# Three places for context chunks, keys ahead of values, and a late rounding of the next stage in a cross-attention kernel

## What was changed

Chunks and their parts have three places in turn instead of two, and are loaded and split three ahead. K 2 comes ahead of V 1 and so on, so that each V but the first stands one place later. Eight score units, where there were seven, are computed before the third of the 32 steps, and the others are spaced wider. ACT rounds the next stage's weights and its first three chunks in steps 20 to 28 (before: weights and two chunks in steps 4 to 10), and POOL makes their rests. The last factor step (F 8) and the normalising move: F 8 of a stage follows V 0 of the next one, just ahead of rb, and the fold comes three projections after rb. Queries are stored to DRAM by two transfers (before: 12) and loaded by six (before: one), besides the mask row.

```diff
--- before.py
+++ after.py
+CS = 3
...
-SCORES_AT = {3: 7, **{5 + 2 * n: 8 + n for n in range(8)}}
-EXP_AT = {3: 6, 5: 7, **{7 + 2 * n: 8 + n for n in range(8)}}
-FACTORS_AT = {23: 0, 24: 1, 25: 2, 26: 3, 27: 4, 28: 5, 29: 6, 30: 7, 31: 8}
-
-SPLIT_W_AT = {4: 0, 6: 1}
-SPLIT_C_AT = {8: 0, 10: 1}
-LOAD_C_AT = {14: 2, 16: 3}
+SCORES_AT = {4: 8, 6: 9, 9: 10, 11: 11, 14: 12, 16: 13, 19: 14, 21: 15}
+EXP_AT = {6: 8, 8: 9, 11: 10, 13: 11, 16: 12, 18: 13, 21: 14, 23: 15}
+FACTORS_AT = {24: 0, 25: 1, 26: 2, 27: 3, 28: 4, 29: 5, 30: 6, 31: 7}
+
+SPLIT_W_AT = {20: 0, 24: 1}
+SPLIT_C_AT = {22: 0, 26: 1, 28: 2}
+
+LOAD_C_AT = {27: 3, 30: 4, 31: 5}
...
-    q_dram = nc.dram_tensor("q_stack", [3 * HD, IC, HPC, TOK], F32, kind="Internal").ap()
+    q_dram = nc.dram_tensor("q_parts", [2, P, IC, TOK], F32, kind="Internal").ap()
...
-        craw = sb("craw", [P, 2, IC, CK], F32, att)
-        c_hi = sb("c_hi", [P, 2, IC, CK], F32R, att)
-        c_lo = sb("c_lo", [P, 2, IC, CK], F32R, att)
+        craw = sb("craw", [P, CS, IC, CK], F32, att)
+        c_hi = sb("c_hi", [P, CS, IC, CK], F32R, att)
+        c_lo = sb("c_lo", [P, CS, IC, CK], F32R, att)
...
-        QST = 2 * 16
-        QSTORED = 3 * HPC * 16
+        QST = (3 * OC + 1) * 16
+        QSTORED = 2 * 16
...
         def order(s):
             ends = [("rb", s), ("normalise", s), ("fold", s)]
-            out = [("K", 0)]
+
             if s == 0:
-                out += [("V", 0), ("x", 0), ("K", 1), ("q", 0), ("V", 1), ("q", 1), ("K", 2), ("split_q", 0),
-                        ("V", 2), ("split_q", 1)]
+                out = [("K", 0), ("V", 0), ("x", 0), ("K", 1), ("q", 0), ("K", 2), ("q", 1), ("split_q", 0), ("V", 1),
+                       ("split_q", 1)]
             else:
-                out += [("V", 0), ("rb", s - 1), ("K", 1), ("normalise", s - 1), ("V", 1), ("fold", s - 1),
-                        ("K", 2), ("V", 2)]
-            out += [("K", 3), ("V", 3), ("K", 4), ("V", 4), ("S", 0), ("E", 0), ("K", 5), ("S", 1), ("E", 1),
-                    ("V", 5), ("S", 2), ("E", 2), ("K", 6), ("S", 3), ("E", 3), ("K", 7), ("S", 4), ("E", 4),
-                    ("V", 6), ("S", 5), ("E", 5), ("A", 0), ("A", 1), ("V", 7), ("S", 6), ("O", 0)]
+                out = [("K", 0), ("V", 0), ("F", (s - 1, 8)), ("rb", s - 1), ("normalise", s - 1), ("K", 1), ("K", 2),
+                       ("V", 1), ("fold", s - 1)]
+            out += [("K", 3), ("V", 2), ("K", 4), ("V", 3), ("S", 0), ("E", 0), ("K", 5), ("S", 1), ("E", 1),
+                    ("V", 4), ("S", 2), ("E", 2), ("K", 6), ("S", 3), ("E", 3), ("K", 7), ("S", 4), ("E", 4),
+                    ("V", 5), ("S", 5), ("E", 5), ("V", 6), ("S", 6), ("A", 0), ("A", 1), ("E", 6),
+                    ("V", 7), ("S", 7), ("E", 7), ("O", 0), ("O", 1)]
             for g in range(2, STAGE_STEPS):
                 at_end = (g - LAG) % GSTEPS == GSTEPS - 1
-                products = [("O", g - LAG)] if g > LAG else []
+                products = [("O", g - LAG)] if g - LAG > 1 else []
                 out += products * at_end + [("A", g)]
-                for what, at in (("S", SCORES_AT), ("E", EXP_AT), ("F", FACTORS_AT)):
+                for what, at in (("S", SCORES_AT), ("E", EXP_AT)):
                     out += [(what, at[g])] if g in at else []
+                out += [("F", (s, FACTORS_AT[g]))] if g in FACTORS_AT else []
                 if s + 1 < STAGES:
                     for what, at in (("W", SPLIT_W_AT), ("C", SPLIT_C_AT), ("load", LOAD_C_AT)):
                         out += [(what, at[g])] if g in at else []
                 out += products * (not at_end)
             out += [("O", g) for g in range(STAGE_STEPS - LAG, STAGE_STEPS)]
-            return out + (ends if s + 1 == STAGES else [])
+            return out + ([("F", (s, 8))] + ends if s + 1 == STAGES else [])
+
+        def slot(s, c):
+
+            return (s * NCH + c) % CS
+
+        def act_splits(s, c):
+
+            return s * NCH + c + 1
...
+                sp.dma_start(craw[:, 2], ctxT[0, 2]).then_inc(craw_in[2], 16)
+                sp.wait_ge(mask_made, 5)
+                sp.dma_start(mask_dram, f32(mask_r)).then_inc(mask_stored, 16)
...
             def store_queries():
-                sp.wait_ge(mask_made, 5)
-                sp.dma_start(mask_dram, f32(mask_r)).then_inc(mask_stored, 16)
                 sp.wait_ge(q_lo_out, 2)
-                for g in range(HPC):
-                    for n, part in enumerate((q_hi, q_hi, q_lo)):
-                        sp.dma_start(q_dram[n * HD:(n + 1) * HD, :, g, :],
-                                     part[g * HD:(g + 1) * HD]).then_inc(q_stored, 16)
+                for n, part in enumerate((q_hi, q_lo)):
+                    sp.dma_start(q_dram[n], part).then_inc(q_stored, 16)
                 sp.wait_ge(mask_stored, 16)
                 sp.wait_ge(q_stored, QSTORED)
             def load_queries(s):
                 b, half = s // 2, s % 2
-                sp.dma_start(f32(qst[0:3 * HD, :, :, :]).rearrange("p o g t -> p (o g) t"),
-                             q_dram[:, half * OC:(half + 1) * OC, :, b * T:(b + 1) * T].rearrange(
-                                 "p o g t -> p (o g) t")).then_inc(q_stacked, 16)
+                for o in range(OC):
+                    for n, part in enumerate((0, 0, 1)):
+                        sp.dma_start(f32(qst[n * HD:(n + 1) * HD, o, :, :]),
+                                     q_dram[part, :, half * OC + o, b * T:(b + 1) * T].rearrange(
+                                         "(g r) t -> r g t", g=HPC)).then_inc(q_stacked, 16)
...
+            def rest_c(s, c):
+                n = slot(s, c)
+                pool.wait_ge(c_hi_made, act_splits(s, c))
+                nc.gpsimd.tensor_tensor(c_lo[:, n], craw[:, n], f32(c_hi[:, n]), ALU.subtract).then_inc(c_made[c], 1)
+
+            def rest_w(s, n):
+                pool.wait_ge(w_hi_made, 2 * s + n + 1)
+                nc.gpsimd.tensor_tensor(w_lo[:, n], wraw[:, n], f32(w_hi[:, n]), ALU.subtract).then_inc(w_made, 1)
...
-                    if what == "V" and s == 0 and n in (0, 1):
-                        split_c(s, n + 2)
+                    if what == "V" and s == 0 and n == 0:
+                        rest_c(0, CS)
                     elif what == "W":
-                        pool.wait_ge(w_hi_made, 2 * s + 3 + n)
-                        nc.gpsimd.tensor_tensor(w_lo[:, n], wraw[:, n], f32(w_hi[:, n]), ALU.subtract).then_inc(w_made, 1)
+                        rest_w(s + 1, n)
                     elif what == "C":
-                        split_c(s + 1, n)
+                        rest_c(s + 1, n)
...
-            split_c(0, 1)
+            for c in range(1, CS):
+                rest_c(0, c)
...
+                last = s * NCH + c - CS
+                wait_chunk(act, last // NCH, last % NCH)
+                act.dma_start(craw[:, slot(s, c)], ctxT[s // 2, c]).then_inc(craw_in[slot(s, c)], 16)
...
+                n = slot(s, c)
+                act.wait_ge(craw_in[n], 16 * ((s * NCH + c) // CS + 1))
+                if s > 0 or c >= CS:
+                    act.wait_ge(v_mm, s * NCH + c - CS + 1)
+                nc.scalar.copy(c_hi[:, n], craw[:, n]).then_inc(c_hi_made, 1)
...
-                        if n + 2 < NCH:
-                            if n >= 2 or s == 0:
-                                load_c(s, n + 2)
+                        if n + CS < NCH:
+                            if n >= CS or s == 0:
+                                load_c(s, n + CS)
                         elif not last:
-                            load_c(s + 1, n + 2 - NCH)
+                            load_c(s + 1, n + CS - NCH)
                         if n == 1 and not last:
                             load_w(s + 1)
...
-                        if n + 2 < NCH:
-                            split_c(s, n + 2)
+                        if n + CS < NCH:
+                            split_c(s, n + CS)
...
                         values_out(s, n)
-                        if n + 2 < NCH and (s > 0 or n >= 2):
-                            split_c(s, n + 2)
+                        if n + CS < NCH and (s > 0 or n > 0):
+                            split_c(s, n + CS)
...
-                        factors(s, n)
+                        factors(*n)
...
-    nc = bacc.Bacc("TRN2", target_bir_lowering=False, num_devices=1)
+    nc = bacc.Bacc("TRN2", target_bir_lowering=False, num_devices=1, dynamic_dma_scratch_size=1024)
```

More of the change, by code:

```diff
@@ L224, in perceiver_kernel @@
         wraw_in = [sem("wraw_in_k"), sem("wraw_in_v")]
-        craw_in = [sem("craw_in_0"), sem("craw_in_1")]
+        craw_in = [sem(f"craw_in_{n}") for n in range(CS)]
         w_hi_made, w_made = sem("w_hi_made"), sem("w_made")
@@ L432, in _ @@
         def _(pool):
-            def split_c(s, c):
-                pool.wait_ge(c_hi_made, s * NCH + c + 1)
```

(23 more changed lines are left out.)

## What the kernel has to compute

```python
q = _split_heads(x @ wq.T + bq) / np.sqrt(HEAD_DIM)
k = _split_heads(memory @ wk.T + bk)
v = _split_heads(memory @ wv.T + bv)
logit = jnp.einsum('bhqd,bhkd->bhqk', q, k)
logit = jnp.where(m, -jnp.inf, logit)
weights = jax.nn.softmax(logit, axis=-1)
out = jnp.einsum('bhqk,bhkd->bhqd', weights, v)
...
return out @ wo.T + bo
```

## Where the time went without the edit

| | |
|---|---|
| time, median of 3 runs | 648.7 us (648.11 to 650.16) |
| the profiled execution | 648.41 us, span 646.3 us, granted clock 0.973 |
| PE busy | 592.6 us (92%) |
| DVE busy | 425.0 us (66%) |
| ACT busy | 315.0 us (49%) |
| POOL busy | 49.8 us (8%) |
| chain that ended last | PE 72%, DVE 13%, ACT 5%, DMA 3%, SPq 2% |

### Its profile

One profiled execution on the slowest core, in us unless ns is written; L12 is line 12 of the kernel. 1 busy time (PEld: TensorE's weight loads), 2 busy tenths in 40 slices (PEclk: granted clock), 3 DMA queues, 4 the chain that ended last, 5 costly groups with the idle time before them and its releaser, 6 DMA issues.

```text
span 646.3 us, 10715 instructions
## 1 busy us (share of the span) xinstructions
PE 592.6 (92%) x4206; PEld 540.2 (84%) x4206; DVE 425.0 (66%) x645; ACT 315.0 (49%) x555; POOL 49.8 (8%) x44
## 2 busy tenths in 40 slices
PE   3994979999889999899999899789979999999998
PEld 3994968999878999789999899476739899999996
DVE  6562778667679576779566799453555677666652
ACT  3222489412589314499314498136415555555531
POOL 4200041000041000050000000001300000000000
PEclk9996999999999999989999999888998999999999
DMA  6858923076913178903068740573003345445500
GB/s 228 240 167 177 216 46 94 2 220 177 233 23 94 39 191 195 228 1 95 1 171 200 188 160 2 203 285 118 1 0 132 136 158 211 171 181 187 191 1 32
DMA packets 35780, 87.21 MB, mean 135 GB/s; under 512 B 5229, under 2 KB 13933, under 8 KB 31480
## 3 DMA queue, kind: packets, MB, share of 16 engines
q1 hardware_dynamic: 27194, 66.71, 35.2%
q10 hardware_dynamic: 8544, 19.93, 10.2%
HBM read 59.33 MB, written 2.11 MB: 95 GB/s over the span
## 4 chain that ended last, share of the span: by engine, by line
PE 72%; DVE 13%; ACT 5%; issue 3%; DMA 3%; SPq 2%; ACTq 0%; DVEq 0%
PE TP L498 27%; PE O L498 9%; PE S L498 8%; PE O L626 6%; PE S L504 6%; PE TP L611 6%; PE S L585 3%; DVE nmx L1066 3%; DVE pt L1159 3%; ACT prob L898 2%; ACT pt L884 2%; PE TP L504 2%; DVE pt L1111 1%; PE S L702 1%; DMA kst<-pt 1%
## 5 line engine op out<-in xcount | busy, mean ns | idle before, releaser
L1159 DVE TENSOR_TENSOR pt<-TP,pt 128x512 fp32r<-128x512 f32 x128 | 84.6, 683 | 25.8 <-ACT pt L884 25.8
L898 ACT ACTIVATE prob<-S,nmx 128x1024 f32<-128x1024 f32 x64 | 72.1, 1127 | 55.5 <-DVE nmx L1066 55.5
L626 PE MATMUL O<-pt,v_pk 128*128 128x256 f32 x512 | 86.3, 297 | 7.0 <-DVE pt L1159 6.6
L498 PE MATMUL TP<-c_hi,w_hi 128*128 128x256 f32 x256 | 75.5, 295 | 10.6 <-DVE c_lo L1029 10.6
L1066 DVE TENSOR_REDUCE nmx<-S 128x1 f32<-128x1024 f32 x64 | 77.7, 1214 | 7.9 <-PE S L585 7.9
L626 PEld LDWEIGHTS O<-pt,v_pk 128*128 128x128 f32 x512 | 70.5, 192 | 14.5 <-DVE pt L1159 10.4
L884 ACT CAST pt<-TP 128x512 fp32r<-128x512 f32 x128 | 72.9, 594 | 15.9 <-PE TP L611 9.9
L611 PE MATMUL TP<-ident,prob 128*128 128x128 f32 x512 | 76.8, 280 | 2.0 <-DVE v_pk L1124 1.4
L498 PE MATMUL TP<-c_lo,w_hi 128*128 128x256 f32 x256 | 73.8, 288 | 0.0
L498 PE MATMUL TP<-c_hi,w_lo 128*128 128x256 f32 x256 | 73.7, 288 | 0.0
L611 PEld LDWEIGHTS TP<-ident,prob 128*128 128x128 f32 x512 | 60.6, 144 | 5.4 <-DVE v_pk L1124 2.4
(11 more groups left out here) (161 smaller groups left out, 1249.9 us busy)
## 6 DMA issues: line engine op xcount, KB each, us to landing
eraw<-w SPq DMA_DIRECT2D x27, 1024.0 KB, 4.8
kst<-pt SPq DMA_DIRECT2D x192, 128.0 KB, 3.5
craw<-ctxT ACTq DMA_DIRECT2D x30, 512.0 KB, 3.7
wraw<-xwT ACTq DMA_DIRECT2D x8, 512.0 KB, 5.3
q_stack<-prob SPq DMA_DIRECT2D x12, 128.0 KB, 3.1
qst<-q_stack SPq DMA_DIRECT2D x4, 384.0 KB
craw<-ctxT SPq DMA_DIRECT2D x2, 512.0 KB, 6.3
prob<-xwT SPq DMA_DIRECT2D x1, 1024.0 KB, 9.0
```

The costliest lines, as they stand in the source:

```text
L498: mm = nc.tensor.matmul(out_ap, l, r, start=(ic == 0 and n == 0), stop=(ic == IC - 1 and n == 2))
L626: mm = nc.tensor.matmul(O[:, at:at + 2 * P], v_pk[:, kt, 2 * p:2 * p + 2, :, :].rearrange("p h n d -> p (h n d)"), pt_part(g, part)[:, pc] ...
L898: nc.scalar.activation(home(h), S[:, 2 * (u % 2):2 * (u % 2) + 2, :].rearrange("p n k -> p (n k)"), ACT.Exp, bias=nmx[one], accum_out=den[ ...
L1159: nc.vector.tensor_tensor(pt_part(n, 1), TP[:, n % TB, :], f32(pt_part(n, 0)), ALU.subtract).then_inc(pt_out, 1)
```

## Timing with the edit

The edit cost 2.1% of the run time.

The changed kernel took 663.4 us (median of four runs, 662.2 to 666.6) against 648.4 us before; the ratio is 1.0213, with a 95% interval of 1.0174 to 1.0251. The prediction was 645 us with an upper bound of 650.5.

What follows compares the result with a forecast made beforehand. The prediction took the stages as bound by PE, busy 88.65 of 94.80 us in stage 1, with its work unchanged. Terms -6 -3 -3 -1.5 +10 = -3.5 gave 645.0 us, range 638.5 to 650.5.

Steps and rivals of the forecast that it cites:

- F 8 at rb: Start of the next stage: PE stands still about 3.3 us at rb, in three stages, +10 us.
- Late splits: Splits moved to steps 20 to 28, beside few exponentials: 2 of about 2.6 us back in three stages, -6 us.
- Query stores: Stage 0: two store issues instead of twelve, five more loads, shorten PE's 9.5 us wait for stacked keys, -3 us.
- Fold waits: Fold's wait for normalising, about 1 us a stage, goes three times with K 1, K 2 and V 1 between, -3 us.
- small waits: PE's small waits: wider spacing of scores and later values take off about 1.5 us.
- The strongest way to a slower kernel: Late splits merely move the 2.6 us stall, 7.5 us of gains remain: about 651 us; slower by over 0.3%: 0.15.

## Looking back

### Why the prediction was wrong

**Why the kernel got slower.** The last step of the softmax factors, F 8 (0.42 us on DVE), now stands behind the output of V 0 (the next stage's first value projection) and the split of a chunk in DVE's order, while PE needs it as soon as V 0 ends, for the broadcast of the factors (rb). PE stands still 3.2 us in each of three stages, 9.6 us, and in two of them then runs for a while at a lower granted clock. With F 8 alone put back where it was, the changed kernel took 648.45 us (ratio 0.9966 to the kernel before) instead of 663.4 (1.0213). With F 8 alone moved in the kernel before, it took 666.4 us (ratio 1.0242). The move is enough for the whole loss, and all of it goes away with it.

**Which step of the forecast failed.** The forecast (645 us) set gains of 13.5 us against a loss of 10 us at rb. The loss was seen and its mechanism right; it was sized too small. The gains are what failed: without the loss the kernel gained about 2 us. The largest wrong step is the 6 us that moving the splits late was to give back.

**F 8 at rb, forecast +10 us.** The mechanism and the stall were right: 9.6 us. The term left out what follows. The forecast held that PE's work stays the same, so that only its idle time can change; but PE's busy time changed with the clock (269.3 us over the three stages, against 265.5 with F 8 back). After the stall the granted clock was 0.88 over 14 us instead of 1.00 in stages 1 and 2, a mean of stretches at 1.2 GHz and at 2.4, and rb and the three projections behind it took 12.22 us instead of 10.43 in stage 1. The three stages together became 13.4 us shorter once F 8 was back (100.57, 100.52 and 95.33 us against 95.56, 95.57 and 91.88). That is 3.8 us beyond the stalls, 3.6 of it in the two stages in which the clock fell. In stage 3 the same stall left the granted clock at 1.00. Where F 8 alone was moved in the kernel before, the clock fell further: rb took 3.5 to 3.8 us in all three stages, against 1.79 without a stall. That an idle TensorE drops to 1.2 GHz is what the Trainium skill, "TensorE: Matmul & The Clock Gate", part "The HAM clock gate", says. The trace agrees behind two of the changed kernel's three stalls and not behind the third.

**Late splits, forecast -6 us.** This step failed, in its sign. It counted ACT's room alone: rounding the next stage's weights and chunks beside few exponentials was to give 2 of 2.6 us back. With F 8 put back, stage 1 of the changed kernel was 3.7 us longer than stage 3, which has no splits; before the change the difference was 2.6. So the late splits cost about 1 us more a stage instead of 2 less. With F 8 back and the splits early again, the difference was 3.0 us (94.90 against 91.87), so the late place itself costs 0.7 us a stage more than the early one. The reason is POOL, which makes the rests of the splits. Late in the stage DVE makes the softmax factors, with two inputs in SBUF, and such an operation waits until POOL's running one ends: 1.35 instead of 0.16 us and 1.41 instead of 0.41. With POOL's late rests cut to a quarter, the ratio fell from 1.0213 to 1.0149 and stage 1 was 1.6 us shorter in its undisturbed part (76.89 against 78.51 us, both at a granted clock of 1.00). That is also less than the same part took with the splits early (77.84). So the room on ACT, which the forecast put at 2 us a stage, was worth about 0.9, an estimate from these two stretches, and POOL's 1.6 us outweighed it. The other 2.1 us of the late splits' cost were not taken apart. Nor were the 0.4 us by which early splits cost more than before the change: there are five roundings instead of four, but the 2.6 us of before compare a stage 1 at a granted clock of 1.00 with a stage 3 at 0.98, and so are likely too small.

**Query stores, forecast -3 us.** Right for the wait, not for the time: the wait of PE for stacked keys went from 9.5 to 6.9 us with two stores instead of twelve, but stage 0 kept only 0.2 us (111.78 us from K 0 to the next K 0, against 111.99). The late splits took 0.7 us of the rest (59.38 us from the projection that starts at 62.18 to the next K 0, the first key projection of stage 1, with F 8 back, 58.69 with the splits early too). The start of the kernel moves by as much from trace to trace: the first 24 matmuls took 4.4 to 5.5 us. So what this step gave cannot be read more closely than to about 1 us.

**Fold waits, forecast -3, and small waits, forecast -1.5 us.** The waits of the fold (PE's last step, on the normalised result) for DVE went as said, from 5.0 to 2.1 us. The small waits grew instead of shrinking. Before, PE waited 6.6 us for exponentials, 6.6 at the products for `pt` (the split probabilities) and 1.4 for values at the transposes, 14.6 in all. After, it waited 13.2 us at the transposes and 6.1 at the products for `pt`, 2.0 for values and 0.6 for a copy by ACT, 21.9 in all. With F 8 back and splits early, they were still 19.5 us. So the new order gave almost nothing: stage 3, which then has neither splits nor a stall, took 91.88 us against 92.20. Why the new spacing of scores lets the transposes wait for `pt` was not taken apart.

**The clock before the change.** The kernel before had low stretches of its own, in the steps of stages 2 and 3: the granted clock was 0.96 and 0.98 there, and stage 2 took 96.00 us where stage 1, at 1.00, took 94.80. With F 8 back, all three stages ran at 1.00. Where both ran at 1.00, in stage 1, the changed order with late splits was 0.8 us slower (95.56) and with early splits 0.1 us (94.90). So what little the version without the stall gained in stages 2 and 3 goes with the clock rather than with fewer waits. No run isolates why the clock held.

**The sum.** Without the F 8 term the forecast was -13.5 us. With F 8 back alone, the kernel gained 0.3% (about 2 us), and with the splits early too 0.5% (646.25 us against 649.6 for the kernel before beside it). The forecast of a faster kernel rested on gains that did not come, and its one loss was too small by the clock. The strongest way to a slower kernel that it named, late splits that give nothing back, was the right place to doubt, but gave only 651 us, since it kept the other gains. About 2 us of the profiled execution's 15.6 us of longer span lie behind the cross attention (243.6 against 241.6 us), in work that the change leaves as it was. Traces of the other versions had 239.7 to 244.1 us there, so it is not put down to the change.

### What to carry to other kernels

When a small operation is moved in an order that all engines share, look at what stands ahead of it on its own engine at the moment its consumer asks: 0.42 us of work cost 3.2 us in each of three stages, and more through the clock. Where PE is busy almost without a gap, add to a new stall what a lower clock can cost behind it (here between 0.3 and 3.1 us a stall). Before work is put on POOL beside DVE, look at the DVE operations in that stretch for such with two inputs in SBUF; room on ACT does not tell. To compare two versions, look for a stretch that ran at the same granted clock in both; here it settled a difference of 0.7 us a stage that the times did not.

### What the runs showed of the hardware

- A DVE operation with two SBUF inputs waits for the end of the POOL operation that is running, and the profile counts the wait as its length: 8 columns took 0.16 us alone, and 1.35 to 2.11 us beside POOL subtractions of about 2.4 us. DVE's subtraction with one input in PSUM stayed at 0.68 us, its reciprocal at 0.19.
- Shortening one engine's work can shift such meetings and lose time: with ACT's late roundings cut to a quarter the kernel took 671.9 us instead of 663.4, and POOL's operations held up three factor steps a stage instead of two.
- The same idle of 3.2 us had unequal effects on the clock. In the changed kernel the granted clock was 0.88 over 14 us behind the first two stalls and 1.00 behind the third; rb (16 matmuls) took 2.60, 3.54 and 2.05 us. With F 8 moved alone in the kernel before it took 3.49, 3.79 and 3.68 us, and 1.79 where there was no stall.
- The clock also fell without such a stall: in the kernel before, the granted clock was 0.96 over stage 2 and 0.98 over stage 3, and PE's longest wait in them was 1.6 us.
